# First attention of a two-layer decoder: the scale of the scores moves into the instruction that adds the mask

### What is the reference?

```python
q = q * cos + _rotate_half(q) * sin
k = k * cos + _rotate_half(k) * sin
k = jnp.repeat(k, rep, axis=1)          # rep = 4
v = jnp.repeat(v, rep, axis=1)
scores = jnp.einsum('bhtd,bhsd->bhts', q, k) * (1.0 / np.sqrt(HD))
scores = jnp.where(mask, scores, -jnp.inf)
att = jax.nn.softmax(scores, axis=-1)
out = jnp.einsum('bhts,bhsd->bhtd', att, v)
out = out.transpose(0, 2, 1, 3).reshape(B, T, H * HD)
return out @ wo
...
x = _layernorm(x + _L1_attn_ref(x, L1_attn_wq, L1_attn_wk, L1_attn_wv, L1_attn_wo), axis=-1)
x = _layernorm(x + _L1_xattn_ref(x, ctx_4096, L1_xattn_Wq, ...), axis=-1)
```

### What does the change do?

In the first attention VectorE multiplies the scores by the scale in the instruction that adds the mask, and the reduction behind it writes the negated maxima straight to `nbias`. The multiplication of the maxima by the scale is left out there, with the wait ahead of it, and the exponential of that attention has a scale of 1.0. The cross attention is as before.

```diff
                 src = pS[u][:, c] if G.cross else sm[:, u, c]
                 a = act.activation(prob[:, u, c], src, ACT.Exp, bias=nbias[:, u, h:h + 1],
-                                   scale=SCALE, accum_out=esum[:, u, h:h + 1])
+                                   scale=SCALE if G.cross else 1.0, accum_out=esum[:, u, h:h + 1])
...
             src = four(pS[u])
             if not G.cross:
-                dve.tensor_tensor(four(sm[:, u, :]), src, causal, ALU.add).then_inc(sf.masked, 1)
+                dve.scalar_tensor_tensor(four(sm[:, u, :]), src, SCALE, causal, ALU.mult, ALU.add).then_inc(sf.masked, 1)
                 dve.wait_ge(sf.masked, n + 1)
-                src = four(sm[:, u, :])
+                dve.tensor_reduce(nbias[:, u, :], four(sm[:, u, :]), AX.X, ALU.max, negate=True).then_inc(sf.bias, 1)
+                return
             dve.tensor_reduce(nmax[:, u, :], src, AX.X, ALU.max, negate=True).then_inc(sf.max, 1)
             dve.wait_ge(sf.max, n + 1)
             dve.tensor_scalar(nbias[:, u, :], nmax[:, u, :], SCALE, None, ALU.mult).then_inc(sf.bias, 1)
```

### What did one profiled run look like?

One profiled execution on the slowest core, in us unless ns is written; L12 is line 12 of the kernel. 1 busy time (PEld: TensorE's weight loads), 2 busy tenths in 40 slices (PEclk: granted clock), 3 DMA queues, 4 the chain that ended last, 5 costly groups with the idle time before them and its releaser, 6 DMA issues.

```text
span 1328.3 us, 18673 instructions
## 1 busy us (share of the span) xinstructions
PE 1293.0 (97%) x6632; PEld 1081.2 (81%) x6632; DVE 820.5 (62%) x1518; ACT 587.2 (44%) x1748; POOL 621.7 (47%) x558
## 2 busy tenths in 40 slices
PE   7998999999999999999999999999999999999897
PEld 6877778888888888888888878888888888888676
DVE  4345241587777777777777655746565665656746
ACT  6445223344444444444444535554554545545510
POOL 4522324455555555555555434464564645544400
PEclk9999999999999999999999999999999999999999
DMA  6132124121111111111111320212121121211001
GB/s 227 56 112 87 49 79 158 64 57 48 40 49 40 49 40 51 46 48 40 49 40 41 95 80 33 62 34 80 35 78 41 55 72 40 64 56 56 17 0 64
DMA packets 56442, 80.82 MB, mean 61 GB/s; under 512 B 5024, under 2 KB 21664, under 8 KB 56352
## 3 DMA queue, kind: packets, MB, share of 16 engines
q1 hardware_dynamic: 56208, 79.38, 19.0%
q10 hardware_dynamic: 144, 0.26, 0.1%
HBM read 64.94 MB, written 14.68 MB: 60 GB/s over the span
## 4 chain that ended last, share of the span: by engine, by line
PE 91%; DVE 5%; ACT 2%; issue 1%; DMA 0%; POOL 0%; SPq 0%; DVEq 0%; ACTq 0%; POOLq 0%
PE ps L326 15%; PE ps L328 14%; PE ps L327 14%; PE ps L333 11%; PE ps L340 11%; PE ps L334 11%; PE ps L1044 8%; PE ps L1027 4%; PE ps L372 1%; DVE xTl L381 1%; PE ps L1645 1%; PE ps L1745 1%; ACT prob L1178 1%; DMA qT<-in_ctx 0%; DVE PTl L1325 0%
## 5 line engine op out<-in xcount | busy, mean ns | idle before, releaser
L333 PE MATMUL ps<-wouth,OTh 128*128 128x512 f32 x528 | 207.1, 392 | 3.9 <-DVE x L1342 2.5
L334 PE MATMUL ps<-woutl,OTh 128*128 128x512 f32 x528 | 206.3, 391 | 0.0
L326 PE MATMUL ps<-xTh,wtl 128*128 128x512 f32 (+2 forms) x496 | 202.8, 409 | 3.3 <-DVE xTl L381 3.3
L328 PE MATMUL ps<-xTh,wth 128*128 128x512 f32 (+2 forms) x496 | 194.4, 392 | 0.0
L327 PE MATMUL ps<-xTl,wth 128*128 128x512 f32 (+2 forms) x496 | 193.6, 390 | 0.0
L1439 POOL TENSOR_TENSOR prob<-prob,rsum 128x512 f32<-128x512 f32 x128 | 133.1, 1040 | 126.3 <-DVE rsum L1360 126.3
L1342 DVE TENSOR_TENSOR x<-ps,x 128x512 f32<-128x512 f32 x128 | 88.5, 691 | 154.1 <-PE ps L340 154.1
L1178 ACT ACTIVATE prob<-sm,nbias 128x128 f32<-128x128 f32 x256 | 99.8, 391 | 165.5 <-DVE nbias L1356 165.5
L1434 POOL TENSOR_TENSOR qT<-m 128x512 f32<-128x512 f32 x64 | 82.7, 1292 | 165.7 <-DVE m L1320 165.6
L1178 ACT ACTIVATE prob<-ps,nbias 128x128 f32<-128x128 f32 x256 | 90.8, 367 | 141.1 <-DVE nbias L1356 141.1
L340 PE MATMUL ps<-wouth,OTl 128*128 128x512 f32 x528 | 141.7, 390 | 0.0
(11 more groups left out here) (213 smaller groups left out, 2599.9 us busy)
## 6 DMA issues: line engine op xcount, KB each, us to landing
raw<-in_w_tile SPq DMA_DIRECT2D x91, 256.0 KB, 2.6
raw<-in_w_out SPq DMA_DIRECT2D x72, 256.0 KB, 2.6
v_kept<-qT SPq DMA_DIRECT2D x32, 256.0 KB, 2.0
VT<-v_kept SPq DMA_DIRECT2D x32, 256.0 KB, 3.5
raw<-in_w_val SPq DMA_DIRECT2D x16, 256.0 KB, 3.0
KT<-k_kept SPq DMA_DIRECT2D x16, 256.0 KB, 3.1
qT<-in_ctx SPq DMA_DIRECT2D x8, 256.0 KB, 6.1
x<-in_x SPq DMA_DIRECT2D x8, 256.0 KB, 6.2
```

What stands on the lines that cost most here:

```text
L326: pe.matmul(o, wl, xh, start=first, stop=False)
L328: return pe.matmul(o, wh, xh, start=False, stop=last)
L333: pe.matmul(o, wh, xh, start=(k == 0), stop=False)
L334: pe.matmul(o, *((wh, xl) if late == "stationary" else (wl, xh)), start=False, stop=False)
```

### What were the times without the change?

| what | before |
| --- | --- |
| time, median of 3 runs | 1330.75 us (1330.38 to 1331.13) |
| profiled execution: time | 1330.53 us |
| profiled execution: span | 1328.3 us |
| TensorE (PE) busy | 1293.0 us, 97% of the span |
| VectorE (DVE) busy | 820.5 us, 62% |
| GpSimd (POOL) busy | 621.7 us, 47% |
| ScalarE (ACT) busy | 587.2 us, 44% |
| granted TensorE clock, mean | 0.996 |
| chain that ended last | PE 91%, DVE 5%, ACT 2%, issue 1% |

### Faster or slower?

The edit hardly moved the run time (-0.15%).

The changed kernel takes 1329.48 us (median of 20 runs, 1327.83 to 1330.34), the kernel before, in runs beside it, 1331.09 us (20 runs, 1330.23 to 1332.52). The ratio is 0.9985, with a 95% interval of 0.9979 to 0.9992: 1.6 us less, and between 1.1 and 2.8 by the interval.

A forecast was written before the change was run, and what follows sets the result against it. The prediction took TensorE to bound the first attention, with VectorE's saving of some 17.5 us nearly all beside it. It subtracted only one wait, 1330.75 - 0.57 = 1330.2 us, with a range of 1329.0 to 1331.3.

The forecast's parts named there:

- nearly all of VectorE's saving: First attention: about 0.27 us less for each of 64 sequences, some 17.5 us of VectorE, nearly all beside TensorE, buying nothing.
- the wait of 0.57 us ahead of the scores at 274.57 us: Start of the first attention: TensorE awaits the query tile; the rotation coming about 0.73 us earlier covers this wait.
- the worth of that place: Start of the first attention: TensorE's wait for the query tile goes, so 0.57 us is subtracted.
- two terms of VectorE's saving: First attention: fused mask instruction 750 ns against 662, 0.09 us more; the small multiplication, 361 ns in the mean, goes.
- the way to a slower kernel by a longer mask instruction: First attention: longer mask instruction lengthens every sequence's path, 64 x 0.09 = 5.6 us, to 1336.4 us; slower by over 0.2%: 0.05.

### Why was the prediction right, and where it was too small?

- **The cause of the gain.** VectorE multiplied the negated maxima by the scale right ahead of a rotation, and TensorE was waiting for the query tile made from that rotation. The multiplication held VectorE for 0.91 us there, because GpSimd was running, and without it TensorE's step took 10.22 us instead of 11.05: 0.83 of the 1.6 us. With the changed form at that one step alone, the kernel took 1329.66 us against 1331.24; with the form at the 63 others only, 1330.97. With a multiplication of the same size put back into VectorE's queue, and nobody waiting for it, the changed kernel took 1331.23. With the multiplication kept but reading PSUM, it took 0.16 us there while GpSimd ran on, and the kernel took 1329.71.
- **Right: the rest buys nothing.** The prediction said that nearly all of VectorE's saving lies beside a TensorE that is full. VectorE lost 15.4 us (820.5 to 805.1), and after that step the first attention runs to its end within 0.01 us of its former length.
- **Right: the place.** It named the wait of 0.57 us ahead of the scores at 274.57 us, at the start of the stage, as the only part of the change on the path.
- **Mis-sized: the worth of that place.** It subtracted 0.57 us, the recorded idle time; the step became 0.83 us shorter. In the kernel before, the transposes ahead of the scores started at 273.40 us, and the scores at 274.57. In the other steps scores start 0.43 us behind their transposes, so they were 0.74 us late; the idle is counted only from the transposes' modelled end, at 274.00. They then took 1.16 us instead of 1.06: their first weights were loaded 0.01 us ahead of them, and 0.10 us ahead after the change.
- **Wrong in two terms of VectorE's saving.** The prediction gave the fused instruction 750 ns, the time of the same operation elsewhere with a scalar for each partition; with a constant it took 661 ns, as the plain addition did with 662, so the way to a slower kernel by a longer mask instruction lost its premise. The rotation came 0.89 us sooner and not 0.73: 0.09 of that is this term, and 0.07 is the step from the start of the reduction to the start of what follows it, 0.72 us before (the multiplication) and 0.65 after (the rotation). The multiplication was priced at 361 ns, a mean that holds the cross attention's 493; the 64 that went took 228 ns. So 15.4 us were saved and not 17.5, which costs nothing beside a full TensorE.
- **Missed: the time outside the span.** It fell from 2.21 to 1.85 us. It did so too with 63 of the 64 multiplications gone, and not with one gone; ten more products on TensorE left it at 2.2. What it hangs on, and what happens in those 0.36 us, no run shows. With the step that makes 0.83 + 0.36 = 1.2 us of the 1.6 measured, inside the interval of 1.1 to 2.8.
- **The remaining 0.4 us** are within the noise here. With that one step alone changed, 1.6 us measured stand against 0.84 in the trace, outside the interval of 1.3 to 3.7. The likeliest place for the rest is TensorE's clock near the end of the cross attention, which the prediction did not consider. There TensorE waits 2.5 us, and in five of the six traces without the products the granted clock fell behind it (0.83 in the mean from 1250 to 1260 us), which makes the closing stretch 78.1 us instead of 76.6. Ten useless products in that wait kept the clock at 1.00 and took the kernel before from 1331.69 to 1330.01 us; with them the change of the one step was worth 0.64 us, without them 1.6. The mean granted clock of all runs fits: 0.9970 to 0.9972 in the three kernels that became faster, 0.9960 to 0.9964 in the kernel before and the two that did not. So the stretch seems to come less often, but why a step 0.8 us shorter, a thousand microseconds earlier, should do that stays open.
- **The total.** 1329.48 us lies within 1329.0 to 1331.3 and the ratio within 0.2%, as forecast, but the fall, 1.6 us from the 1331.09 of the runs beside it, was nearly three times the 0.57 us. The place was right by its mechanism; that the total stayed in the range, with half of the fall from terms that the prediction did not have, owes something to the range's width.

### What carries over to other kernels?

Where TensorE is full, look for the one wait at the head of a stage, follow it back through the queue of the engine behind it, and ask what stands ahead of the releaser: here one of 64 instructions of four elements per partition carried the gain that the trace shows. When a tiny VectorE instruction from SBUF to SBUF has a maximum far above its median (171 and 908 ns here), compare its end with the end of GpSimd's running instruction; fusing it away or letting it read PSUM took the wait away alike. Price a removed wait from start to start of the waiting engine's work and not by the recorded idle, and check the clock behind every long wait of TensorE before a change of a microsecond is explained.

### What did the runs show of the hardware?

- **A small multiplication in SBUF waits for GpSimd.** In the first attention of the kernel before it took 0.17 us each of the 40 times that GpSimd ran nothing beside it, and 0.24 to 0.91 us the 24 times that GpSimd did; at 0.91 GpSimd's 1.04 us instruction had just begun, and it ended at 271.17 where GpSimd's ended at 271.14. Read from PSUM, all 64 took 161 to 164 ns. The Trainium skill, SBUF — State Buffer, section Who interferes with whom, says that a tensor_scalar in SBUF can take the port pair shared with GpSimd and that whichever comes second blocks until the other's instruction is over; these traces agree. The same section of the Trainium skill says that an instruction with at most one input in SBUF and outside the two-port modes does not contend; the fused mask instruction, with one input in PSUM, varied only between 651 and 693 ns, which fits.
- **A scalar operand's kind shows in the time.** The same operation on 128x512 out of PSUM took 661 ns with a constant and 749 ns with a scalar for each partition; the second also has other arithmetic (an addition and a subtraction) and writes another type, so these runs do not separate the causes.
- **Useless work can pay.** Ten products put into a wait of 2.5 us made the kernel before 1.7 us faster, ratio 0.9986 (0.9977 to 0.9995), because the granted clock stayed at 1.00, the level of 2.4 GHz, where it had fallen to 1.2 GHz for part of 1250 to 1260 us (0.83 in the mean). The Trainium skill, TensorE: Matmul & The Clock Gate, section Part 1: The HAM clock gate (the "warmup" mystery), says that the lower level is the default, that activity lifts it, and that the chip's judging does not start with the kernel. That activity keeps the clock up is what the products show; the last would fit two traces that reached the wait within 0.1 us of each other, one with the stretch and one without, but no run here shows it.
- **Time outside the span.** The device time exceeded the traced span by 2.21 us in the median, and by 1.82 to 1.90 with 63 and 1.80 to 1.90 with 64 multiplications fewer, in every run of these two kernels.
